# Local attention layers: feed-forward part per sequence instead of per half batch, and one loop over all 24 sequences

**Trace summary.** The page is one execution under the profiler, slowest core; times in us unless marked ns, Lnnn a source line. Parts: engine busy times, 40 slices in busy tenths (PEclk is TensorE's granted clock), DMA queues, the critical chain, the costliest instruction groups (busy, mean ns, idle before and its releaser), DMA issues. The chain is left out here.

```text
span 4006.7 us, 52931 instructions
## 1 busy us (share of the span) xinstructions
PE 3174.5 (79%) x18875; PEld 1880.5 (47%) x18875; DVE 2277.9 (57%) x5890; ACT 2099.5 (52%) x4438; POOL 398.5 (10%) x318
## 2 busy tenths in 40 slices
PE   6999999998866677777777777777758888288888
PEld 4666666665443244343443443434423333056665
DVE  3666666664333475775766757657646664733332
ACT  3545545453344366566674666656726665143333
POOL 1010100000000111220211202212111110000000
PEclk9999999998877798998998999999979998677788
DMA  2000000000000000000000000000011110000000
GB/s 60 13 7 9 11 9 13 7 7 9 29 17 9 28 1 17 12 17 6 7 17 12 1 22 7 17 14 1 1 29 30 26 26 7 25 3 3 3 1 27
DMA packets 41579, 55.48 MB, mean 14 GB/s; under 512 B 6652, under 2 KB 35080, under 8 KB 40424
## 3 DMA queue, kind: packets, MB, share of 16 engines
q1 hardware_dynamic: 41032, 51.64, 4.9%
q10 hardware_dynamic: 288, 0.46, 0.1%
HBM read 41.41 MB, written 0.52 MB: 10 GB/s over the span
## 5 line engine op out<-in xcount | busy, mean ns | idle before, releaser
L2391 ACT ACTIVATE shared<-shared 128x128 f32<-128x128 f32 (+1 forms) x768 | 381.8, 500 | 186.8 <-DVE shared L2232 184.6
L2227 DVE CUSTOM_DVE_ANT_0 shared<-psum,const 128x128 f32<-128x128 f32 (+1 forms) x768 | 204.3, 303 | 261.7 <-PE psum L2011 245.3
L2019 PE MATMUL psum<-ident,shared 128*128 128x128 f32 x1152 | 216.2, 299 | 164.9 <-DVE shared L2242 164.9
L845 ACT ACTIVATE shared<-psum 128x512 f32<-128x512 f32 (+1 forms) x256 | 139.9, 546 | 369.8 <-PE psum L656 369.8
L742 DVE CUSTOM_DVE_ANT_0 shared<-psum,shared 128x1024 f32<-128x1024 f32 (+1 forms) x256 | 243.3, 988 | 130.2 <-PE psum L636 128.3
L1380 DVE TENSOR_REDUCE shared<-psum 128x1 f32<-128x1024 f32 (+1 forms) x256 | 243.6, 986 | 102.5 <-PE psum L1231 98.7
L1473 ACT ACTIVATE shared<-psum 128x512 f32<-128x512 f32 (+1 forms) x448 | 228.5, 568 | 98.8 <-PE psum L1242 98.4
L1961 PE MATMUL psum<-shared 128*128 128x512 f32 x384 | 222.2, 708 | 66.2 <-DVE shared L2193 59.9
L2400 ACT ACTIVATE shared<-psum 128x384 f32<-128x384 f32 x384 | 186.1, 485 | 164.7 <-PE psum L2019 164.0
L1900 POOL TENSOR_TENSOR shared<-shared,minus_half 128x16 f32<-128x16 f32 x48 | 139.0, 2895 | 1253.3 <-DVE shared L2210 1253.3
L636 PE MATMUL psum<-shared 64*128 64x512 f32 (+1 forms) x1024 | 253.0, 532 | 12.6 <-DVE shared L735 11.7
(11 more groups left out here) (323 smaller groups left out, 6507.1 us busy)
## 6 DMA issues: line engine op xcount, KB each, us to landing
shared<-in_lqkv SPq DMA_DIRECT2D x6, 1536.0 KB, 6.5
shared<-shared SPq DMA_DIRECT2D x366, 25.0 KB
shared<-in_w SPq DMA_DIRECT2D x32, 193.0 KB, 2.4
shared<-in_mask_i SPq DMA_DIRECT2D x4, 800.5 KB, 4.1
shared<-in_ctx SPq DMA_DIRECT2D x4, 768.0 KB
shared<-in_lwo SPq DMA_DIRECT2D x6, 512.0 KB, 4.1
shared<-in_w1e SPq DMA_DIRECT2D x18, 129.0 KB, 2.1
shared<-in_w2e SPq DMA_DIRECT2D x18, 128.0 KB, 2.2
```

The lines of the kernel that those rows point to most:

```text
L2019: out = pe.transpose(k.bank(2 + h % 2)[:, c * P:(c + 1) * P], k.l_probs[:, h % 8, c * P:(c + 1) * P], k.ident[:])
L2227: out = dve.tensor_tensor_reduce(k.l_masked[:, h % 4, c:c + w], k.bank(h % 2)[:, c:c + w], k.const[:, BAND + c:BAND + c + w], 1.0, LOWEST, ...
L2391: out = act.activation(k.l_probs[:, h % 8, o:o + w], k.l_masked[:, h % 4, c:c + w], ACT.Exp, bias=k.l_nmax[:, h % 4, t:t + 1], scale=k.l_r ...
```

**Starting point.**

| what | value |
|---|---|
| median of three runs | 3998.32 us |
| the profiled execution itself | 4008.53 us |
| its span in the trace | 4006.7 us |
| TensorE (PE) busy | 3174.5 us, 79% |
| VectorE (DVE) busy | 2277.9 us, 57% |
| ScalarE (ACT) busy | 2099.5 us, 52% |
| GpSimd (POOL) busy | 398.5 us, 10% |
| the six layers, about | 1394 us to 2940 us of the span |

**Computes.**

```python
def attn_layer(x, Wqkv, qs, ksc, Wo):
    qkv = x @ Wqkv                                   # 128 -> 3 * 1024
    q, k, v = jnp.split(qkv, 3, -1)
    ...
    q = l2norm(q) * qs
    k = l2norm(k) * ksc
    q = q * cos * scale + rotate_half(q) * sin * scale
    k = k * cos * inv + rotate_half(k) * sin * inv
    out = local_attention(q, k, v)                   # each query sees itself and the 32 keys before it
    return out @ Wo

def ffn_layer(x, g, bln, W1, b1, W2, b2):            # 128 -> 2 * 341 -> 128
    xn = (x - mu) / jnp.sqrt(var + 1e-05) * g + bln
    a, gate = jnp.split(xn @ W1 + b1, 2, -1)
    return a * jax.nn.gelu(gate, approximate=False) @ W2 + b2
```

**Change tried.** The six layers become one loop over 24 sequences of 16 heads. The feed-forward part works on one sequence (256 columns) at a time, two slots of 16 heads behind that sequence's attention, and has accumulator bank 3 to itself (and 6 once, for the third gate). The transposed probabilities keep bank 2 alone and are made one step later. The projections' weights are loaded in two parts. The core of the diff, with the functions of TensorE in full where they differ; VectorE and ScalarE follow the same pattern:

```diff
+NS = NB * DEPTH
+HEADS = NS * LH
...
-            pe.wait_ge(k.l_pT, H - 1 + FREE)
...
-                out = pe.transpose(k.bank(2 + h % 2)[:, c * P:(c + 1) * P], k.l_probs[:, h % 8, c * P:(c + 1) * P],
-                                   k.ident[:])
...
+        pe.wait_ge(k.l_pT, H + FREE)
...
+            out = pe.transpose(k.bank(2)[:, c * P:(c + 1) * P], k.l_probs[:, h % 8, c * P:(c + 1) * P], k.ident[:])
...
-        for step in range(LAYER_HEADS + 4):
-            n, h = divmod(step, LH)
-            if n < NB and h % 2 == 0:
-                scores(n, h)
-            if 3 <= step < LAYER_HEADS + 3:
-                probs_T(*divmod(step - 3, LH))
-            if step >= 5 and step % 2 == 1:
-                output(*divmod(step - 5, LH))
-            if n < NB - 1:
...
-        if not last:
-            qk(NB, 0, 1)
-        out_projection(NB - 1)
-        if not last:
-            values(NB, 0)
-        mean(1)
-        if not last:
-            transposes(NB, 0, 0, 0)
-            transposes(NB, 0, 0, 1)
-        var(1)
...
-        hidden(1, 0)
-        hidden(1, 1)
...
+    def gates(n):
+        pe.wait_ge(k.ln_done, LN["layers"] + n + 1 + FREE)
+        pe.wait_ge(k.l_f_ld, 64 * (n // NB + 1))
+        gate(n, 0, k.bank(3)[:, 0:S])
+        gate(n, 1, k.bank(3)[:, S:2 * S]).then_inc(k.l_f_psum, 1)
+        pe.wait_ge(k.l_v, min(2 * (n + 3) + 1, 2 * NS) + FREE)
+        gate(n, 2, k.bank(6)[:, 0:S]).then_inc(k.l_f_psum, 1)
...
+    for step in range(HEADS + 2 * LH):
+        N, h = divmod(step, LH)
+        if N < NS and h % 2 == 0:
+            scores(N, h)
+        if 2 <= N:
             if h == 0:
+                mean(N - 2)
+            if h == 2:
+                var(N - 2)
+        if step % 2 == 0 and 6 <= step < HEADS + 6:
+            output(*divmod(step - 6, LH))
+        if 4 <= step < HEADS + 4:
+            probs_T(*divmod(step - 4, LH))
+        if 1 <= N <= NS and h == 6:
+            out_projection(N - 1)
+        if 2 <= N:
+            if h == 6:
+                gates(N - 2)
+            if h == 8:
+                hidden(N - 2, (0, 1))
+            if h == 10:
+                hidden(N - 2, (2,))
+            if h == 12:
+                hidden_out(N - 2)
+        if N < NS - 1:
+            if h in (0, 2):
+                qk(N + 1, 0, h // 2)
+            if h == 4:
+                values(N + 1, 0)
+            if h in (4, 5):
+                transposes(N + 1, 0, 0, h - 4)
+            if h in (8, 10):
+                qk(N + 1, 1, h // 2 - 4)
+            if h in (8, 9):
+                transposes(N + 1, 0, 1, h - 8)
+            if h == 12:
+                values(N + 1, 1)
+            if h in (13, 14):
+                transposes(N + 1, 1, 0, h - 13)
+            if h == 15:
+                transposes(N + 1, 1, 1, 0)
+                transposes(N + 1, 1, 1, 1)
```

VectorE now prepares the second token tile's keys at head 15 (`keys(N + 1, 1)`; before at 13) and no longer splits its rotation in two steps. On ScalarE, logarithm and exponential of the norm stand together at head 3, and the three Gelu activations together at head 7:

```diff
+    def gates(n):
+        act.wait_ge(k.l_f_ld, 64 * (n // NB + 1))
+        for m, (_, w) in enumerate(FCH):
+            act.wait_ge(k.l_f_psum, 4 * n + 1 + m // 2)
+            bank = k.bank(3)[:, m * S:(m + 1) * S] if m < 2 else k.bank(6)[:, 0:S]
+            act.activation(k.l_gate[m][0:w, :], bank[0:w, :], ACT.Gelu, bias=k.l_cols[0:w, 5 + m:6 + m])\
+               .then_inc(k.l_gelu, 1)
```

More of the change, by code:

```diff
@@ L1908, in l1f_gpsimd @@
[L1908 to L1911, removed]
+    half = k.minus_half[:, 0:1].to_broadcast([P, LH])
+    for n in range(0, NS):
+        for t in range(2):
+            pool.wait_ge(k.l_ss_ready, 4 * n + 2 * t + 2)
+            pool.tensor_tensor(k.l_rnk[:], k.l_ss[:, t, 1], half, ALU.pow).then_inc(k.l_rn, 1)
+            pool.tensor_tensor(k.l_rnq[:, n % 2, t, :], k.l_ss[:, t, 0], half, ALU.pow).then_inc(k.l_rn, 1)
@@ new lines, in qk @@
+    def qk(n, t, x):
+        b = 2 * n + t
+        if t == 0 and x == 0:
+            pe.wait_ge(k.l_xs, n + 1)
+            pe.wait_ge(k.l_v, 2 * n + FREE)
+            pe.wait_ge(k.l_qkv_ld, 16 * (n // NB + 1))
+        elif x == 0:
+            pe.wait_ge(k.l_v, 2 * n + 1 + FREE)
+            if n >= 2:
+                pe.wait_ge(k.l_res, n - 1 + FREE)
+            if n >= 3:
+                pe.wait_ge(k.l_gelu, 3 * (n - 2))
+        else:
+            pe.wait_ge(k.l_rot, b * 2 + 1 + FREE)
+        for c in range(2):
+            w = x * INNER + c * HALF
+            out = pe.matmul(k.bank(5 + c)[:], k.xs_n[:, t * P:(t + 1) * P], k.wqkv[:, w:w + HALF],
+                            start=True, stop=True)
+        out.then_inc(k.l_qk_psum, 1)
@@ new lines, in values, with transposes @@
+    def values(n, t):
+        pe.wait_ge(k.l_rot, 4 * n + 2 * t + 2 + FREE)
+        pe.wait_ge(k.l_vw_ld, 16 * (n // NB + 1))
+        for c in range(2):
+            w = 2 * INNER + c * HALF
+            out = pe.matmul(k.bank(5 + c)[:], k.xs_n[:, t * P:(t + 1) * P], k.wqkv[:, w:w + HALF],
+                            start=True, stop=True)
+        out.then_inc(k.l_v_psum, 1)
+    def transposes(n, t, x, g):
+        b = 2 * n + t
+        if x == 0:
+            pe.wait_ge(k.l_added, b * 2 + 1 + FREE)
+        else:
+            pe.wait_ge(k.l_qh, b + 1 + FREE)
+        pe.wait_ge(k.l_tr, tr_at(n, t, x, g) + FREE)
+        for c in range(4):
+            out = pe.transpose(k.bank(7)[:, c * P:(c + 1) * P],
+                               k.qk_tok[:, x, (4 * g + c) * P:(4 * g + c + 1) * P], k.ident[:])
+        out.then_inc(k.l_tr_psum, 1)
@@ new lines, in out_projection, with scores @@
+    def out_projection(n):
+        pe.wait_ge(k.l_wo_ld, 16 * (n // NB + 1))
+        pe.wait_ge(k.l_v, min(2 * (n + 2) + 1, 2 * NS) + FREE)
+        pe.wait_ge(k.l_oT_ready, (n + 1) * (LH // 2) + FREE)
+        for c in range(INNER // P):
+            out = pe.matmul(k.bank(5)[:, 0:S], k.l_wo[:, c, :], k.l_oT[:, n % 2, c, :], start=(c == 0),
+                            stop=(c == INNER // P - 1))
+        out.then_inc(k.l_y_psum, 1)
+    def scores(n, h):
+        H = n * LH + h
+        if h == 0:
+            pe.wait_ge(k.l_tr, tr_at(n, 1, 1, 1) + 1 + FREE)
+        c, s = h // 2, n % 2
+        pe.wait_ge(k.l_taken, H + FREE)
+        for part in range(2):
+            for a in range(2):
+                r = slice(a * LD, (a + 1) * LD)
+                if part == 0:
+                    pe.matmul(k.bank(a)[:, 0:K0], k.l_qT[r, s, c, 0:P], k.l_kT[r, s, c, 0:P], start=True, stop=True)
+                else:
+                    pe.matmul(k.bank(a)[:, K0:K0 + K1], k.l_qT[r, s, c, P:S], k.l_kT[r, s, c, P - WINDOW:S],
+                              start=True, stop=True).then_inc(k.l_s_psum, 1)
@@ new lines, in probs_T, with output @@
+    def probs_T(n, h):
+        H = n * LH + h
+        pe.wait_ge(k.l_norm, H // 2 + 1 + FREE)
+        pe.wait_ge(k.l_pT, H + FREE)
+        for c in range(3):
+            out = pe.transpose(k.bank(2)[:, c * P:(c + 1) * P], k.l_probs[:, h % 8, c * P:(c + 1) * P], k.ident[:])
+        out.then_inc(k.l_pT_psum, 1)
+    def output(n, h):
+        H = n * LH + h
+        pe.wait_ge(k.l_pT, H + 2 + FREE)
+        if h == 0:
+            pe.wait_ge(k.l_v, 2 * (n + 1) + FREE)
+        pe.wait_ge(k.l_oT_ready, H // 2 + FREE)
+        for block in range(2):
+            for a in range(2):
+                v, o = slice((h + a) * LD, (h + a + 1) * LD), k.bank(4)[a * LD:(a + 1) * LD, :]
+                if block == 0:
+                    pe.matmul(o[:, 0:S], k.l_vt[:, n % 2, 0, v],
+                              k.l_pTs[:, (h + a) % 4, 0:2, :].rearrange("p c q -> p (c q)"), start=True, stop=False)
+                else:
+                    out = pe.matmul(o[:, P:S], k.l_vt[:, n % 2, 1, v], k.l_pTs[:, (h + a) % 4, 2, :],
+                                    start=False, stop=True)
+        out.then_inc(k.l_pv, 1)
@@ new lines, in mean, with var, gate @@
+    def mean(n):
+        pe.wait_ge(k.l_fxs, n + 1)
+        pe.wait_ge(k.l_fres, n + FREE)
+        pe.matmul(k.bank(3)[:, 0:S], k.mean_w[:], k.xs[:, columns_of(n)], start=True, stop=True).then_inc(k.ln_mean, 1)
+    def var(n):
+        pe.wait_ge(k.ln_sq, LN["layers"] + n + 1)
+        pe.matmul(k.bank(3)[:, 0:S], k.mean_w[:], k.sq[:, 0, 0:S], start=True, stop=True).then_inc(k.ln_var, 1)
+    def gate(n, m, out):
+        c, w = FCH[m]
+        return pe.matmul(out[0:w, :], k.l_w1[:, FI + c:FI + c + w], k.xs[:, columns_of(n)], start=True, stop=True)
@@ new lines, in gates, with hidden @@
+    def gates(n):
[5 more added lines that the diff above has]
+        gate(n, 2, k.bank(6)[:, 0:S]).then_inc(k.l_f_psum, 1)
+    def hidden(n, ms):
+        if 0 in ms:
+            pe.wait_ge(k.l_gelu, 3 * n + 2)
+        else:
+            pe.wait_ge(k.l_hT, 3 * n + 2 + FREE)
+        for m in ms:
+            c, w = FCH[m]
+            out = pe.matmul(k.bank(3)[0:w, m % 2 * S:(m % 2 + 1) * S], k.l_w1[:, c:c + w], k.xs[:, columns_of(n)],
+                            start=True, stop=True)
+        out.then_inc(k.l_f_psum, 1)
@@ new lines, in hidden_out @@
+    def hidden_out(n):
+        pe.wait_ge(k.l_hT, 3 * (n + 1) + FREE)
```

(233 more changed lines are left out.)

514 lines of the change are left out of this document (36 added, 478 removed).

**Predicted.** VectorE was taken to carry the layers: 1014 us work + 20 for narrower tiles + 379 loop idle - 35 + 36 + 25 = 1439 us, 107 under 1546; predicted 3885 us, range 3810 to 3955.

**After the run.** Run time went up by 1.3%.

The changed kernel takes 4050.36 us (median of five runs, 4049.76 to 4070.06) against 3998.32 us: ratio 1.0131, 95% interval 1.0112 to 1.0150. It is slower, by about 52 us. The profiled execution after took 4070 us with a span of 4068.3 us; the profiled one before had a span of 4006.7 us. The other four runs after lie at 4050 us, so the profile after is of the slowest one: the two spans differ by 61.6 us, some 10 us more than the medians do, and the layers in them by 76 us, as the rest of the program took 14 us longer in the profiled run before. TensorE's granted clock over the whole span was 0.855 in the profiled run after and 0.871 in each of the other four.

What follows compares the result with a forecast made beforehand.

Steps and rivals of the forecast that it cites:

- VectorE's idle time: In the six layers: 379 us idle in the head loop, 63 us per layer, was taken to stay, apart from 35 us given back.
- the table loads: On ScalarE: four per sequence, 96 against about 71, at 1.28 us each, taken to fit because ScalarE has room.
- the idle time of the borders: Between layers: five 61 us borders and half the last go, their work threaded between heads; VectorE is busy 36 us of each.
- The later transposition: In the head loop: loosens TensorE's 165 us wait for the division, with 35 us given back in the sum.
- VectorE's wait for scores: In the head loop: 257 us of VectorE's idle time, claimed to stay because scores still have two banks.
- Preparing keys at head 15: At each of 24 slot borders: TensorE, ScalarE and VectorE meet, about 1.5 us each, 36 us more.
- Filling and draining: At the start and end of the one pipeline over all sequences: an estimated 25 us more.
- The strongest way to the other side: In the head loop: TensorE keeps 74% utilization, 1163 us of work take 1572, kernel 4069 us; chance of slower 0.07.

**Why the prediction was wrong.**

The prediction took 107 us off the six layers and gave 3885 us (3810 to 3955), faster with a chance of 0.87. The kernel takes 4050.36 us, against 3998.32 us before. The step that failed is VectorE's idle time: its work came out as forecast (1039 us in the layers, 1034 forecast), its idle time was put at 405 us (379 in the loop, less 35, and 36 and 25 more) and measured 597 us. It still measured 531 us when the wait described next was taken out, and had been 535 us before the change.

**The main cause of the loss** is one place in VectorE's order. In its loop the kernel before multiplies with the norm's reciprocal deviation two heads behind the logarithm; the changed kernel does it at head 3, in the very step in which ScalarE works it out, and that takes ScalarE 3.5 us with its two table loads. VectorE waited 121.6 us there, 5.1 us for each sequence, and everything behind it in its stream, the rotation for the next sequence first, came late for TensorE. With the multiplication alone moved to head 5 ("the norm moved" below), VectorE's wait there fell to 11.6 us and the kernel took 4003.09 us, ratio 1.0004 to the kernel before in place of 1.0131: the whole loss of 1.3%. The prediction had no term for it. It counted the table loads, 96 against 71, and put them aside because they "fall on ScalarE, which has room". ScalarE had room (62% busy in the layers), but the engines that wait for its result in order had not: with the loads taken out of the changed kernel it took 3914.37 us, 3.5% less, part of it by the same stall, which shrank to 23.4 us. The Trainium skill's page "ScalarE: Activation LUTs" (section "Rules for kernel authors") says to group activations by table set and do all of one set before switching. The two kernels without loads agree that switching costs: 82 us for 71 loads before, 140 us for 94 after.

**The missing gain** is a second fault, and it lies in the sum itself. The prediction took VectorE's idle time inside the loop to stay what it is and the idle time of the borders, the stretches between layers in which no heads run, to be won. In the border of 61 us VectorE was busy only 36 us. But TensorE was busy 42.8 us of it, 70%, hardly less than the 74% of the loop. Moving that work between the heads did not fill holes of a fixed size; it made the loop longer at about the same utilization: 53.5 us for a slot of 16 heads without a feed-forward part, 68.2 us with it (64.9 us with the norm moved), for 12.3 us more of TensorE work (52.2 less 39.9 us for a slot). At the loop's 74%, the 42.8 us of a border are an estimated 58 us of loop, against the 61 us that the border took. That TensorE's share sets this is argued from the rows, but the parity that it implies was measured three times: 4003.09 us with the norm moved, 3999.62 us with ScalarE's copy of the transposed probabilities moved ahead of its norm and gates too, and 3914.37 against 3921.59 us when neither kernel has table loads. In all of them five borders are gone and nothing is gained that can be told from the timing. TensorE's share in the layers is 73 to 76% in every variant. With the norm moved, a full slot is 1.7 us shorter than a sequence was before, 35 us over 21 slots, which fill and drain of the one pipeline take back; the 23 table loads more than before are in that time too. No run had the norm moved and no table loads.

**The terms one by one.** The later transposition was to loosen TensorE's 165 us of waiting for the division: they went, to 6 us, but no time came of it, since other waits of TensorE took their place (130.2 us for ScalarE's copy of the transposed probabilities, and 113.2 us for VectorE's rotation once that copy alone had been moved ahead). VectorE's wait for scores was to stay: right, 236.9 against 257.1 us. Preparing keys at head 15, where three engines meet, was put at 36 us in all: the slots without a feed-forward part take 53.5 us and those of the loop before about 50 (64 row maxima from 1647.6 to 1848.7 us, with half a layer's feed-forward part among them), 3 us for each sequence or some 70 us in all; keys, the later transposition and the single bank were not told apart in that, except that the bank alone cost nothing in the kernel before (ratio 1.0005). Filling and draining was put at 25 us: the two last slots alone take 52 us, with TensorE busy for 32 of them and at a clock of 0.62, so the drain was put at half of what it is; a drain belonged to each layer before as well, however, as part of its border.

**The strongest way to the other side**, that the loop keeps TensorE's utilization of 74% and the kernel ends at 4069 us, was near the measured 4050 us, in part by luck. Its mechanism is half of what was found: the utilization did stay (76%, and 75% with the norm moved). But with the norm moved the utilization was the same and the kernel took 4003.09 us; what brought the measured time near its number is the stall, which it named only as handovers inside the loop.

**The clock's part is open.** The granted clock in the layers fell from 0.93 to 0.80 in the profiled runs, and the same products took longer: those of the values' projection 837 ns each against 734 ns with the norm moved. Within one kernel a lower clock goes with a longer time: the changed kernel took 4070.06 us at 0.855 over the whole span and about 4050 us at 0.871 in the other four runs, the kernel before 3996.44 us at 0.906 and 4013.03 us at 0.898. Between kernels it does not decide by itself: with ScalarE's copy alone moved ahead the clock was 0.870 to 0.873, as in the changed kernel, and the time 4074.18 us; with the norm moved it was 0.88 and the time level with the kernel before, at 0.90. Part of the lower clock goes with the stalls. In one of them, in the slot that holds 1635 us of the changed kernel's trace, TensorE stood still from 1633.31 to 1637.57 us; the granted clock was 1.00 from 1633.3 to 1635 us and 0.51 (1.2 of 2.4 GHz nearly throughout) from 1635 to 1645 us, and the four products of the next projection took 3.78 us, against 2.42 us in the kernel that had the norm moved. The Trainium skill's page "TensorE: Matmul & The Clock Gate" (section "HAM oscillation — how this bites in real kernels") describes this, a wait that lets the clock fall so that the next products run slow; the stretch agrees, with the fall to 0.51 inside the wait and the slow products behind it. How much of the 52 us came through slower products was not separated from the stall: no run holds the clock.

**Still open**: what holds the loop at about three quarters of TensorE, once the norm has its slack. The largest waits left with the norm moved are ScalarE for the transpositions (268 us), VectorE for scores (239 us) and TensorE for the row maximum (119 us), a ring of handovers with two banks of scores; none of these was changed alone. The three Gelus together at head 7 were not moved by themselves either.

**What to carry to other kernels.**

When work is moved into a loop, ask for each engine what it will stand in front of: an instruction that waits for another engine's chain has to be placed a step or two behind that chain, with its own engine's other work between, or it holds up everything behind it. Price a chain of another engine with its table loads (here 3.5 us for two activations of under 0.5 us each), even if that engine has room. And before the idle time of a border is booked as gain, estimate what its work will take in the loop: the border's work on the busiest engine divided by the utilization that the loop reaches. Here 42.8 us at 74% are 58 of the border's 61 us, and the kernels came out level; that the rule holds elsewhere is not shown.

**What the runs showed of the hardware.**

A wait that is removed may not be worth anything: with ScalarE's copy moved ahead of its norm and gates, TensorE waited 111 us less for the copy and the kernel was 0.45% slower; TensorE waited for VectorE's rotation instead, which was still held up behind the norm. A table load of ScalarE lasted 1283 ns in each of 94 cases, and in the one looked at the activation behind it began 0.01 us after its end (1633.64 + 1.28 us, next start 1634.93 us). The Trainium skill's page "ScalarE: Activation LUTs" (section "What ACT_TABLE_LOAD costs") gives the same duration and a drain of about as much again, 2.66 us in all; ScalarE's last activation ended at 1633.62 us and the first with the new table began at 1634.93 us, so no such second part is visible here, and the measurement decides. What the kernels gained for each load taken out was also nearer to the load alone than to that figure: 1.15 us in the kernel before, and 1.49 us in the changed one, where the stall at the norm shrank with it.
